# Products of zeros on TensorE where four stages of a two-layer transformer kernel begin

## The diff under test

A helper issues products of a 128x128 block of zeros with 128x512 zeros (bf16) into a PSUM bank that holds nothing at that time. It is called at the start of four stages.

```diff
+def zero_products(pe, sh, bank, count):
+    for _ in range(count):
+        pe.matmul(bank, sh.zeros[:, 0:P], sh.zeros[:], start=True, stop=True)
...
# narrow_attention, TensorE; pe.wait_ge(s_masks, 1) stands ahead of this loop
                     if kind == "X":
                         _, k, i, c, h = step
                         p, qi = plan.units[k]
+                        if step == plan.steps[0]:
+                            zero_products(pe, sh, O[:], 14)
                         out = slot(step)
                         ops.loaded(pe, p, qi)
...
                         m.then_inc(s_ring, 1)
+                        if plan.steps.index(step) < plan.steps.index(("H", 1, 0)):
+                            zero_products(pe, sh, O[:], 1)
...
                         h = 1 if kind == "H" else 0
+                        if step in (("H", 0, 0), ("H", 1, 0)):
+                            zero_products(pe, sh, O[:], 16)
                         if h and j == 0:
                             pe.wait_ge(s_row[k % 2], 64 * (k // 2 + 1))
...
# middle, TensorE
                         _, q, c = step
+                        if step == ("XT", 0, 0):
+                            zero_products(pe, sh, DN[:, 0, :], 10)
+                            for r, b in ((0, 2), (0, 4), (1, 2)):
+                                applied(pe, 0, r, b)
+                                zero_products(pe, sh, DN[:, 0, :], 8)
+                        if step == ("ZT", NQ - 1, 0):
+                            pe.wait_ge(s_y, 2 * NQ)
+                            zero_products(pe, sh, DN[:, 0, :], 6)
                         if kind != "VT":
                             applied(pe, q, 1 if kind == "XT" else 3, BQ)
...
# own_attention, TensorE
+                fill = {("Q", 0): 12, ("QP", 0): 12, ("S", 0, 0): 4, ("QP", 1): 8}
+                bank = Y[:].rearrange("p s d -> p (s d)")
                 for step in plan.steps:
                     kind, u = step[0], step[1]
                     h, hs = u % 2, slice(u % 2 * P, (u % 2 + 1) * P)
+                    zero_products(pe, sh, bank, fill.get(step, 0))
...
# own_experts, TensorE
+                zero_products(pe, sh, DN[:, 0, :], 20)
                 pe.wait_ge(s_app, 2)
...
                 m.then_inc(s_log, 1)
+                zero_products(pe, sh, DN[:, 0, :], 6)
                 pe.wait_ge(s_xl, 1)
                 gate_up(0)
                 gate_up(1)
+                zero_products(pe, sh, DN[:, 0, :], 8)
                 pe.wait_ge(s_comb, 1)
```

## The computation

```python
# T = 2048 rows, D = 256; _layernorm over the row
x = x + _layernorm(_L0_attn_ref(_layernorm(x), w_project, w_out))   # 16 heads of 16, causal softmax
x = x + _layernorm(_L0_ffn_ref(_layernorm(x), gate, up, down))      # inner size 1024, silu(gate) * up
x = x + _layernorm(_L1_attn_ref(_layernorm(x), ...))                # 16 heads of 128, causal
x = x + _layernorm(_L1_ffn_ref(_layernorm(x), ...))                 # 64 experts of 64, best 8, one shared
```

## Baseline

| | |
|---|---|
| median of 3 runs | 1270.94 us (1250.43, 1270.94, 1277.86) |
| profiled execution | 1253.86 us; span of its slowest core, core 2: 1252.1 us |
| spans of the eight cores | 1240.5 to 1252.1 us, mean granted clock of TensorE 0.936 to 0.947 |
| busy, share of the span | TensorE 87%, VectorE 62%, ScalarE 52%, GpSimd 20% |
| longest waits of TensorE at the four starts | masks (VectorE, L703) 5.9 us; row maxima by DMA 12.0 us in two waits (8.2 the longest); norms applied (ScalarE, L1076) 18.7 us in three (14.1 the longest); low parts of the first queries (VectorE, L1548) 9.9 us in two and of its weights (GpSimd, L1304) 8.2 us; norms ahead of the experts (ScalarE, L1783) 9.7 us |
| TensorE busy in the windows of 5 us at a granted clock of 0.50 | 5.35 us from 585 to 600 us, 6.57 us from 780 to 795 us, 7.56 us in 1145 to 1160 and 1170 to 1175 us |

### Its profile

One profiled execution on the slowest core, in us unless ns is written; L12 is line 12 of the kernel. 1 busy time (PEld: TensorE's weight loads), 2 busy tenths in 40 slices (PEclk: granted clock), 3 DMA queues, 4 the chain that ended last, 5 costly groups with the idle time before them and its releaser, 6 DMA issues. The chain is left out here.

```text
span 1252.1 us, 20971 instructions; the slowest of 8 cores (1240.5 to 1252.1 us)
## 1 busy us (share of the span) xinstructions
PE 1088.1 (87%) x7520; PEld 787.7 (63%) x7528; DVE 770.5 (62%) x1741; ACT 645.2 (52%) x1031; POOL 256.3 (20%) x370
## 2 busy tenths in 40 slices
PE   5768999999998989994899996699999999985897
PEld 4634444444443444433788885488888888874897
DVE  4466787878888787833445553655555555543687
ACT  4412566666666666673435542345444444443665
POOL 4010012212212212104212313522312222200100
PEclk9955899999999999997999998699999999997798
DMA  3150031404040413002000001101011101002880
GB/s 107 34 62 1 10 48 24 59 19 52 19 55 16 61 19 44 2 2 73 1 1 2 1 1 38 56 1 35 2 34 35 34 1 35 18 1 78 235 247 10
DMA packets 27265, 49.11 MB, mean 39 GB/s; under 512 B 4891, under 2 KB 20957, under 8 KB 25053
## 3 DMA queue, kind: packets, MB, share of 16 engines
q1 hardware_dynamic: 27165, 47.78, 18.1%
HBM read 34.59 MB, written 0.33 MB: 28 GB/s over the span
## 5 line engine op out<-in xcount | busy, mean ns | idle before, releaser
L718 DVE TENSOR_REDUCE x_own<-n_M 128x1 f32<-128x512 f32 (+3 forms) x640 | 347.8, 601 | 61.0 <-PE n_M L607 54.8
L607 PE MATMUL n_M<-keys,queries 62*128 62x512 f32 (+2 forms) x640 | 242.5, 459 | 42.3 <-DVE x_own L718 27.8
L632 PE MATMUL n_S<-queries,keys 64*128 64x512 f32 (+2 forms) x640 | 231.5, 445 | 14.2 <-DMA queries<-oL 12.0
L607 PEld LDWEIGHTS n_M<-keys,queries 62*128 62x128 f32 x640 | 115.3, 197 | 182.4 <-DVE x_own L718 141.7
L688 ACT ACTIVATE X<-n_S 128x1024 f32<-128x1024 f32 (+3 forms) x160 | 140.5, 900 | 75.5 <-PE n_S L632 73.8
L688 ACT ACTIVATE N<-n_S 128x1024 f32<-128x1024 f32 (+3 forms) x160 | 141.3, 898 | 73.6 <-PE n_S L632 71.7
L632 PEld LDWEIGHTS n_S<-queries,keys 64*128 64x128 f32 x640 | 106.2, 189 | 27.1 <-DMA queries<-oL 12.8
L1492 ACT CAST w_ptH<-w_TR 128x512 fp32r<-128x512 f32 x80 | 46.8, 585 | 103.8 <-PE w_TR L1399 103.8
L1416 PE MATMUL w_O<-w_rowsH,w_ptH 128*128 128x256 f32 x320 | 95.7, 299 | 3.8 <-DVE w_ptL L1599 3.2
L1346 PE MATMUL w_S<-xH,w_reach 128*128 128x512 f32 x256 | 89.9, 403 | 1.4 <-DVE w_reach L1551 1.4
L1416 PE MATMUL w_O<-w_rowsH,w_ptL 128*128 128x256 f32 x320 | 89.8, 281 | 0.0
(11 more groups left out here) (283 smaller groups left out, 2511.7 us busy)
## 6 DMA issues: line engine op xcount, KB each, us to landing
e_wS<-in_expert_weights SPq DMA_DIRECT2D x4, 1920.0 KB, 25.1
X<-in_L_attn_x SPq DMA_DIRECT2D x8, 512.0 KB, 7.8
e_wS<-in_expert_weights SPq DMA_DIRECT2D x2, 1536.0 KB, 13.9
e_gate<-gates SPq DMA_DIRECT2D x4, 704.0 KB, 22.1
queries<-oL SPq DMA_DIRECT2D x128, 2.0 KB
mask_own<-in_L_gate_up SPq DMA_DIRECT2D x8, 256.0 KB, 2.8
keys<-xH SPq DMA_DIRECT2D x16, 128.0 KB, 4.7
queries<-xH SPq DMA_DIRECT2D x16, 128.0 KB, 5.4
```

The costliest lines, as they stand in the source:

```text
L607: m = pe.matmul(out[:, 0:max(width, 2 * P)], ops.side(queries, h)[:, p % 2, i * P:(i + 1) * P], ops.side(keys, h)[:, p % 2, c * TQ:c * TQ ...
L632: m = pe.matmul(S[:, n % 2, h, at:TQ], ops.side(keys, h, 2)[:, p % 2, j * P:(j + 1) * P], ops.side(queries, h, 2)[:, p % 2, qi * TQ + at:( ...
L718: dve.tensor_reduce(pieces[:, k % 2, h, i % BQ, c:c + 1], src[:, 0:width], AX.X, ALU.max)\
```

## Expected

It took TensorE to bound the narrow attention, left at half clock after waits at all four starts; about 5 us net there plus 6 us at the others gave 11 us off 1250.43 us: 1241 us, range 1226 to 1266 us.

## On the chip

Run time went up by 1.3%.

The changed kernel is slower: 1.0131 times the kernel before, 95% interval 1.0107 to 1.0154, or about 16 us more. Its four times were 1264.33, 1268.34, 1268.57 and 1272.55 us (median 1268.45); the kernel before, with one run more, had 1250.43, 1251.64, 1270.94 and 1277.86 us, of which the last two come from disturbed executions and are left out of the ratio.

The account below looks back on a forecast made before the run.

Parts of the forecast that it names:

- about 5 at the narrow attention: First start: 10 us back later, less 3 to 6 us delay of the first maxima, about 5 us net.
- The single products fit beside a reduction if the clock is up: Narrow attention: the single zero product after each maximum fits beside a VectorE reduction at full clock, 0.22 us per product.
- the maxima alone do not lose by the half clock: Narrow attention, 90 to 100 us: VectorE's reductions, busy 9.38 of 10 us, set the pace despite the 0.50 clock.
- the clock would stay up over the maxima: Narrow attention: condition for the singles to fit beside reductions and for the first start's about 5 us net gain.
- a clock that does not rise as the way to the other side: Over the maxima: about 55 singles of 0.44 us and the first 14 add up to 25 us, for 1277 us.
- The first 14 zeros, 3 to 6 us of delay: Narrow attention's start: 14 products behind the wait for the masks, ending at 64.79 us, delay the first maxima 3 to 6 us.
- The 16 zeros inside the two waits: Narrow attention: the 16 products ahead of each score lie inside the waits for the row maxima.
- 10 us back once TensorE sets the pace: Narrow attention, 107 to 133 us: at full clock these 26 us would take about 15 to 17, or 10 us back.
- 6 us at the three other starts: Other starts: half-clock windows hold 19.5 us, so 9.7 us at most; 6 us taken, part being behind other engines or DMA.

## Looking back

### Why the prediction was wrong

It forecast 1241 us, a gain of 11 us: about 5 at the narrow attention and 6 at the other starts. Measured was a loss of 1.31%, about 16 us. The main cause is the 49 single products of zeros, one after each of the first 49 maxima: without them, and with all else of the change kept, the kernel took 0.9994 times the kernel before (0.9947 to 1.0041), and with them alone 1.0248 times. They moved the first scores of the second unit from 109.1 to 131.0 us, on the path of everything that follows.

- **"The single products fit beside a reduction if the clock is up" is the step that failed.** The prediction laid a product of 0.22 us, read from a row of products of one kind, beside VectorE's reduction. At full clock the next maximum starts 0.32 us after a zero product does, and the next zero product 0.43 us after the maximum: a step of 0.75 us, where the kernel before needed 12.9/24 = 0.54 us on average, at half clock. TensorE became the engine that sets the pace: busy 17.90 of 17.90 us over the first 24 maxima, VectorE 12.86. That costs 5 us though the clock is 1.00. The Trainium skill, "TensorE: Matmul & The Clock Gate", section "Back-to-back issue gap", gives 518 cycles at 2.4 GHz as the isolated gap from one product of 512 columns to the next; an estimate from it is 0.216 us. The trace agrees for zeros in a row: 16 of them in 3.62 us with the last one's 0.39, so 3.23/15 = 0.215 us each. Between zeros (bf16, 128 rows) and maxima (f32, 62 rows) it shows 0.32 and 0.43; why these steps are longer was not tested.
- **That the maxima alone do not lose by the half clock was about right.** Without the singles, and with the clock up for part of the time (0.64 and 0.70), the two blocks of 24 maxima took 12.3 and 14.3 us against 12.9 and 15.2 at 0.50. But the row of 10 us from which VectorE's pace was read (busy 9.38 us) has TensorE busy for 9.58 of them, so at half clock TensorE had little room for another product.
- **That the clock would stay up over the maxima failed too.** It rose on the first 14 zeros, held for the first 24 maxima, and fell at 95.6 us, after 1.5 us in which TensorE waited for the row of maxima; the next 24 maxima ran at half clock with steps of 1.26 us for maxima of 512 columns, and took 30.8 us instead of 15.2. With 24 zeros in place of 16 the clock held on seven of eight cores and this block took 19.2 us on one of them, against 29.8 us on the core where it fell. So about 11 of the 23.7 us by which the first scores of the second unit came late are the half clock, and the singles at full clock are about 5 in the first block (17.9 against 12.9) and 4 in the second (19.2 against 15.2). That the wait is what drops the clock is likely but not shown: without the singles it fell within the first maxima, on three cores with no idle time of TensorE over 0.15 us since it had risen. The prediction named a clock that does not rise as the way to the other side, with up to 25 us and a chance of 0.07 for a loss over 2%: the mechanism was there and under-weighted, and it was not thought of that the zeros cost anything at full clock. Its price was low as well: 55 products (there are 49) of 0.44 us and the first 14 make 27 to 30 us and not 25, and with the singles alone, at half clock throughout, the 49 moved the first scores of the second unit by 30.2 us, or 0.62 us each.
- **The first 14 zeros, 3 to 6 us of delay.** The size was right: the first maximum starts at 70.3 instead of 65.4 us. But it is not what was lost. In the run without singles the first maximum starts at 71.0 us, 5.6 us late, and the first scores at 88.7 us against 87.1 before, 1.6 us late: the wait for the row of maxima, 8.6 us on the slowest core before, takes up most of the delay.
- **The 16 zeros inside the two waits.** True of the first wait, false of the second: there a single and the 16 run 6.09 us at a clock that is still mostly half, and the stretch from the end of the maxima to the first scores grew from 5.0 to 7.1 us.
- **10 us back once TensorE sets the pace.** The mechanism was right and the size was that of one core. From the second unit's first scores to the end of the narrow attention the median core went from 459.2 to 454.4 us: 4.8 us back. On core 2, whose rows the prediction read, it was 463.2 to 454.5, or 8.7. Its clock was back for good only at 132.9 us, as late as on the two cores with the next longest spans (133.2 and 131.2 us); on core 0, one of the two fastest, it was back 19 us earlier (windows of the kernel before on the two cores):

```profile
core 0: us, PE busy (x) PEld busy (x) DVE busy (x) ACT busy (x) POOL busy (x), PEclk, DMA share, GB/s
113.50:132.90 19.40, 17.77 (x135) 8.16 (x135) 17.36 (x36) 11.65 (x15) 1.63 (x4) 1.00 0.00 1
core 2: us, PE busy (x) PEld busy (x) DVE busy (x) ACT busy (x) POOL busy (x), PEclk, DMA share, GB/s
112.00:132.90 20.90, 19.95 (x92) 8.78 (x92) 13.88 (x27) 7.67 (x10) 1.64 (x4) 0.50 0.01 1
```

- **6 us at the three other starts.** At most a part was there: their zeros alone gave a ratio of 1.0003 (0.9975 to 1.0032). In the traces the middle is 1.5 to 2 us shorter in all four kernels with its zeros (201.1 us before, 199.1 to 199.6), the second attention 0.6 to 4 us shorter, and the way from its end to the experts' first down products 1 to 2 us longer (26.1 before, 27.1 to 28.4). The clock did rise at these starts, to 0.83, 0.88 and 0.77 in stretches of about 30 us that had 0.67, 0.69 and 0.56 before. From the end of the narrow attention to the middle's first gate products the median core still took 26.5 us (26.2 before); the middle's gain comes behind that. At the experts the zeros themselves stand in the chain that ended last (start, length, what):

```profile
1171.27 1.97 PE e_LG L1785 x8
1173.25 2.56 PE e_DN L47 x6
1175.81 3.71 PE e_AB L1761 x24
1179.52 1.74 PE e_DN L47 x8
1181.91 1.69 DMA gates<-e_gT
1184.34 4.61 DMA e_gate<-gates
```

The same products in the chain of the kernel before:

```profile
1160.23 4.51 PE e_AB L1738 x24
```

Six zeros at half clock and eight more take 2.56 and 1.74 us of that chain, and the 24 products between them win 4.51 - 3.71 = 0.80 us. Halving TensorE's time at half clock was the wrong sum there: the starts end by norms, low parts and DMA, in which TensorE has a small part. That is argued from the traces; no run had the zeros of one stage alone.

- **What was left of the forecast.** With the singles left out the median core's span was 1240.5 us against 1244.6 before, so about 4 of the 11 us are there in the profiled executions; the ratio of 0.9994 is too wide to show them.

### What to carry to other kernels

Work put on an engine to keep its clock up is free only inside a wait whose end it does not reach; behind every item of a loop it can make its engine the one that sets the pace, as here, and then costs its start-to-start time, which is read between the products that will stand beside it and not from a row of its own kind. Before such a change is priced, look at every core: the slowest core's half-clock stretch may be longer than theirs, and the others show what is left without it. A higher mean clock and a busier engine are not a gain; follow one event (here the first scores of the second unit) through both traces.

### What the runs showed of the hardware

TensorE can be busy all the time and stay at 1.2 GHz: with the singles alone it was busy 29.24 of 30.20 and 31.23 of 31.70 us with maxima of 62 rows and zeros of 128 rows in turn, and the granted clock was 0.50 throughout. The same alternation kept the clock at 1.00 for 17.9 us once 14 zeros in a row had raised it, and after it had fallen it came back within 17 zeros in a row. Without the zeros in between, the maxima lost the raised clock within 3.4 to 6.8 us, though TensorE was busy 11.40 of the 12.30 us of that block on the slowest core. The page's busy share does not show which of the two happens; the granted clock of the stretch does.

Executions of one program on the eight cores differ in when the clock changes: before the change it came back at 112 to 118 us on six cores, four of them with one more dip of 3 to 7 us, and at 133 us on two. With the blocks of 24 one core of eight lost it at 98.5 us, and the kernel's time was that core's: 1266.1 us, where the next slowest core took 1257.4.
